# Filling the experts' slot rows in 26 small transfers instead of six large ones

### Which function is being tuned?

```python
x = x + L0_xattn(layernorm(x), ctx, ...)     # 16 heads of 16
x = x + L0_moe(layernorm(x), ...)            # top 2 of 8 experts, relu, H = 1024
x = x + L1_xattn(layernorm(x), ctx, ...)
x = x + L1_fp4_ffn(layernorm(x), ...)        # w_down(silu(gate) * up), blocks of 16
```

### Which lines change?

The tiles are cut into 13 stretches of three instead of three stretches of 13. Each entry of the list of fills is now a single transfer (one stretch, one of the two halves t) and there are 26 entries. ScalarE issues one entry ahead of exponential 4 of a group, in the first 26 of the 32 groups; it used to issue two transfers ahead of exponential 0 of batches 0, 6 and 7. The bytes and the semaphore's final count for the fills follow from the same lists.

```diff
                 if name == "E":
-                    if background and args == (0, 0) and b in (0, B - 2, B - 1):
-                        for dst, src, done in background[max(0, b - B + 3)]:
+                    if args[1] == UNITS // 2 and b * G + args[0] < len(background):
+                        for dst, src, done in background[b * G + args[0]]:
                             nc.scalar.dma_start(dst, src).then_inc(done, 16)
                     exponentials(b, *args)
...
-FILLS = 3
+FILLS = 13
 assert SLOT_TILES % FILLS == 0
...
             third = SLOT_TILES // FILLS
             fill = [[(rows[t][:, n * third:(n + 1) * third, :],
-                      nowhere[:, t, :].unsqueeze(1).broadcast_to([P, third, ZW]), filler) for t in range(ST)]
-                    for n in range(FILLS)]
+                      nowhere[:, t, :].unsqueeze(1).broadcast_to([P, third, ZW]), filler)]
+                    for n in range(FILLS) for t in range(ST)]
```

### Where does the old version spend its time?

How to read it: one execution, slowest core, us unless ns; L and a number is a source line. 1 busy time by engine, 2 the same in 40 slices (tenths; PEclk the granted TensorE clock), 3 DMA queues, 4 the chain that set the end, 5 groups by cost and what they waited for, 6 DMA issues and landing times. The chain is left out here.

```text
span 2029.9 us, 32833 instructions
## 1 busy us (share of the span) xinstructions
PE 1711.4 (84%) x11268; PEld 1200.8 (59%) x11268; DVE 1582.6 (78%) x2646; ACT 1188.2 (59%) x1774; POOL 780.5 (38%) x605
## 2 busy tenths in 40 slices
PE   2999999999480159999999991799999999489997
PEld 1434444444270159999999991344444444289997
DVE  4768888888428158999999984588888888489995
ACT  2457777766320057777777761277777767355653
POOL 3222223330006656777777763211212220035453
PEclk9779999999755579999999995699999999789998
DMA  5734444464022467777777754544444441200000
GB/s 155 208 96 116 123 120 125 116 180 116 6 80 100 180 218 218 217 217 219 221 217 218 221 164 118 148 121 122 119 122 125 117 114 48 88 6 17 21 21 21
DMA packets 180357, 262.96 MB, mean 130 GB/s; under 512 B 19488, under 2 KB 115232, under 8 KB 180256
## 3 DMA queue, kind: packets, MB, share of 16 engines
q1 hardware_dynamic: 155872, 232.65, 39.5%
q0 software_dynamic: 14304, 18.69, 4.4%
q10 hardware_dynamic: 10080, 10.30, 1.9%
HBM read 168.90 MB, written 92.16 MB: 129 GB/s over the span
## 5 line engine op out<-in xcount | busy, mean ns | idle before, releaser
L547 DVE TENSOR_REDUCE mx_l<-side_bank_l 128x1 f32<-128x512 f32 x1024 | 653.2, 684 | 140.9 <-PE side_bank_l L638 129.7
L473 ACT ACTIVATE probs_l<-s_bank_l 128x1024 f32<-128x1024 f32 x512 | 503.0, 1023 | 131.8 <-PE s_bank_l L629 127.5
L638 PE MATMUL side_bank_l<-ks_l,qs_l 48*128 48x512 f32 x1024 | 389.5, 484 | 29.0 <-DMA ks_l<-rowsK_l 25.5
L638 PEld LDWEIGHTS side_bank_l<-ks_l,qs_l 48*128 48x128 f32 x1024 | 169.4, 192 | 300.1 <-DVE mx_l L547 169.1
L629 PE MATMUL s_bank_l<-qs_l,ks_l 49*128 49x512 f32 x1024 | 272.6, 444 | 7.2 <-DMA qs_l<-mrow_l 5.8
L647 PE MATMUL o_bank_l<-probs_l,v_ones_l 128*32 128x512 f32 x2048 | 276.4, 613 | 0.1
L1601 POOL TENSOR_TENSOR e_w_lo<-e_w_raw,e_w_hi 128x512 fp32r<-128x512 f32 x152 | 227.7, 1653 | 16.7 <-ACT e_w_hi L1647 14.7
L1695 DVE TENSOR_TENSOR e_w_lo<-e_w_raw,e_w_hi 128x512 fp32r<-128x512 f32 x160 | 202.3, 1267 | 38.8 <-ACT e_w_hi L1647 38.8
L1647 ACT ACTIVATE e_w_hi<-e_w_raw 128x512 fp32r<-128x512 f32 x312 | 193.7, 623 | 45.0 <-DMA e_w_raw<-w_dram 44.1
L1659 ACT ACTIVATE e_h_bank<-e_h_bank,e_b 128x256 f32<-128x256 f32 x312 | 139.0, 445 | 109.7 <-PE e_h_bank L1746 109.3
L1744 PE MATMUL e_h_bank<-e_zT_hi,e_w_hi 128*128 128x256 f32 x624 | 179.5, 288 | 1.6 <-DVE e_zT_lo L1700 1.5
(11 more groups left out here) (235 smaller groups left out, 3582.8 us busy)
## 6 DMA issues: line engine op xcount, KB each, us to landing
e_w_raw<-w_dram SPq DMA_DIRECT2D x78, 1024.0 KB, 8.3
qs_l<-rowsQ_l SPq DMA_DIRECT2D x128, 192.0 KB, 3.5
ks_l<-rowsK_l SPq DMA_DIRECT2D x128, 192.0 KB, 4.4
rowsK_l<-k_hi_l SPq DMA_DIRECT2D x64, 256.0 KB
rowsQ_l<-q_hi_l SPq DMA_DIRECT2D x64, 256.0 KB
z_rows<-nowhere ACTq DMA_DIRECT2D x6, 1677.0 KB, 13.9
e_z<-z_rows SPq DMA_DIRECT2D x39, 258.0 KB, 2.7
rowsK_l<-k_lo_l SPq DMA_DIRECT2D x32, 256.0 KB
```

The lines of the kernel that those rows point to most:

```text
L473: nc.scalar.activation(probs[:, kt, 2 * pl:2 * pl + 2, :], s_bank[u % 2][:, :, :], ACT.Exp, scale=SCALE).then_inc(over("E"), 1)
L547: nc.vector.tensor_reduce(mx[:, g, at:at + 1], bank_of["X", (g, j), b][:, :], AX_X, ALU.max).then_inc(over("RX"), 1)
L638: nc.tensor.matmul(bank_for(b, "X", g, j)[:, :], qs[rows_of, 2 * g + pl, t * P:(t + 1) * P], ks[rows_of, 2 * g + pl, :], start=True, stop= ...
```

### How fast was the old version?

| | before |
|---|---|
| time, median of 3 | 2024.49 us (2022.72 to 2025.29) |
| the profiled execution's own time | 2031.72 us |
| its span | 2029.9 us |
| PE busy | 1711.4 us (84%) |
| DVE busy | 1582.6 us (78%) |
| ACT busy | 1188.2 us (59%) |
| z_rows<-nowhere, issued on ACT's queue | 6 transfers of 1677.0 KB |
| first and last of them issued | 72.0 and 476.7 us |

### What did the forecast say?

The prediction took large fills to cost 17.5 us through late maxima loads that stall TensorE and lower its clock. Less 5 us for issues, 12.5 us off 2024.5 gave 2012 us, 8 in 10 between 2004 and 2024.

### What happened to the run time?

Slower: a run takes 1.2% more time than it did.

| | before | after |
|---|---|---|
| median | 2024.89 us (4 runs) | 2052.52 us (4 runs, 2050.29 to 2054.84) |
| ratio | | 1.0125, interval 1.0108 to 1.0143 |
| the profiled execution's own time | 2031.72 us | 2053.71 us |
| first attention, from the first to the last load of maxima | 509.5 - 67.0 = 442.5 us | 529.2 - 65.9 = 463.3 us |
| second attention, the same | 424.1 us | 427.6 us |

The kernel became 27.6 us slower, where 12.5 us faster was forecast. In the two traced executions, which differ by 22.0 us, 20.8 us lie in the first attention, where the change acts.

The account below looks back on a forecast made before the run.

Parts of the forecast that it names:

- 387 KB in the middle of a group, so no spread should be 4 us late: First attention: cutting each transfer to 387 KB mid-group should leave no spread 4 us late, recovering 17.5 us.
- the chain of cause: First attention: fills delay a q_lo spread about 4 us, SyncE's maxima load waits behind it, TensorE waits 6.5 us.
- The old loss at 100:140: First attention, 100:140: 33 reduces where 48 fit, with a lowered clock after the stall; 12.5 us lost.
- small fills nudging the maxima past their slack: First attention: small fills might still make the maxima late, so less comes off; no size or chance of its own.
- The size of the old loss: First attention: 12.5 us in 100:140 and 5 us in 440:470, together 17.5 us to be recovered.
- The price of the issues: ScalarE's queue, first attention: 0.2 us for each of 26 groups, 5 us charged as an estimate.
- its way to a slower kernel, 2033 us: 26 issues each delay an exponential 1.0 us, all passed on by TensorE: 8.5 us slower; chance of slower 0.08.

### Why was the prediction wrong?

**The main cause.** The small fills put one wait of 2.7 to 4.6 us for a load of maxima into each of batches 1 to 6: six waits, 21.0 us, against two waits, 5.8 us, before. With the fills left exactly where the change puts them and only that load issued ahead of the next batch's second spread of keys, the kernel took 2014.5 us instead of 2052.5 and the waits were gone. The first attention, from its first to its last load of maxima, took 425.8 us instead of 463.3. Of these 37.5 us, 21.0 are the waits. The granted clock fell behind each of the six: it read 0.75 and 0.91 in the two 10 us windows from 280 to 300 us, where the kernel with the swap read 1.00. Busy time at a lowered clock adds up to about 14 us behind the waits, an estimate from windows of 5 us. Another 3.5 us of the same kind lie in 80:90, ahead of the first wait (0.65 against 1.00). They are not shown to come of the change: the kernel with tiny transfers in place of the fills had no wait and read 0.63 there.

**The step that failed: "387 KB in the middle of a group, so no spread should be 4 us late".** Taken by its words it came true, but it did not remove the loss. The prediction took the harm to go with the delay of a single spread and didn't look at what the new places collide with. Exponential 4 of group 0 comes just when SyncE issues the first spread of the next batch's queries. In one batch of the trace, the next load of rows then started 8.2 us after the spread's last issue instead of 5.9, and in the other batches too it was 7.2 to 8.6 us up to the last fill, where the kernel before had two late ones (9.5 and 10.2) among spreads of mostly 5.6 to 6.0. Exponential 4 of group 1 comes with the keys' spread, right ahead of the maxima's load, and adds to it. With the fill of group 0 alone moved to group 3 the waits were 2.3 us and the kernel took 2022.6 us; with that of group 1 alone moved, 7.1 us and 2030.8 us. (Both sums of waits are from the fastest of ten executions.) Neither fill alone explains the 21.0 us; together they use up a slack that the prediction called little and yet took to be enough. With tiny transfers issued at the same places the spreads' waits fell from 98.5 to 74.4 us in all and TensorE waited no more, so the bytes make the delay and not the issues.

The Trainium skill, in DMA: Bandwidth & Descriptors, section "Issuing engines are not separate DMA queues", says that transfers started by different engines run on the same 16 DMA engines and interleave there. The trace agrees: fills on ScalarE's queue made SyncE's spreads late, by the 8.2 against 5.9 us above.

**What held: the chain of cause.** The prediction said that the old fills cost through a late spread, a late load of maxima and the clock after it. With that load alone taken ahead in the kernel before, the first attention lost 16.4 us in the traced executions, and the waits went from 5.8 to 0.5 us. The old loss at 100:140 did vanish with the change (49 reduces for 33). The sum was wrong because the same chain came back six times. The prediction did name this, as small fills nudging the maxima past their slack, but only as something that makes the gain smaller and without a price. Six waits at the loss it had itself worked out for one, 17.5 / 2, would have been 52 us.

**The size of the old loss was read from one execution, and it was too high.** The 17.5 us come from the trace of an execution of 2031.7 us, and the forecast took them off the median of 2024.5. By the medians the maxima's load taken ahead gained only 5.3 us in the kernel before (2020.6 to 2015.3 us). The changed kernel with the same swap lay 11.4 us below the kernel before that was timed beside it (2025.9 to 2014.5 us). So even with no wait and no charge for issues, 2024.5 - 17.5 = 2007 us was not to be had: with the waits gone the two kernels took 2014.5 and 2015.3 us, near 2031.7 - 17.5 = 2014.2. This put the forecast too low, but it did not turn its sign.

**The price of the issues was too high.** The prediction charged 5 us for 26 issues, and its way to a slower kernel, 2033 us, was ScalarE held up by them. Each took 0.38 us. With the load of maxima taken ahead, the first attention took 425.8 us with 26 small fills and 426.1 us with six large ones, so the added issues cost nothing that shows. With 26 tiny transfers issued in the same places and the real ones put off to the end, it took 428.9 us. The outcome fell on the slower side, but not by that way.

**The clock.** In the kernel before, the wait of 3.1 us in 100:110 was followed by 20 us at a granted clock of 0.50, that is 1.2 GHz (windows: us, busy and matmuls, clock, DMA share, GB/s):

```profile
110.00:120.00 10.00, 10.00 (x37) 0.50 0.22 64
120.00:130.00 10.00, 10.00 (x39) 0.50 0.38 94
```

The change had 66 and 60 matmuls in these windows at a clock of 1.00. Its own waits brought less time at the lower clock each: 0.75 and 0.91 in the two windows from 280 to 300 us, around the one that ended at 286 us. The Trainium skill, in TensorE: Matmul & The Clock Gate, section "HAM oscillation — how this bites in real kernels", describes a kernel in which each pass waits for its data and starts again at the lower clock. The trace shows the same pattern with one wait for each of six batches. A wait does not always do it: with the fill of group 1 moved, five waits of 0.4 to 1.8 us left the clock at 1.00, and one of 1.3 us was followed by 0.87.

### What carries over to other kernels?

Background transfers cost by what they meet, and not by their size alone: cutting one burst into many pieces at a fixed place of a loop repeats its collision in every turn, so lay the new issue times over the timeline of the critical queue first. Where a queue issues in order, put the small load that an engine waits for ahead of the bulk transfer that nobody needs yet; here this swap of two words was worth 38 us in the changed kernel and with it small and large fills gave the same first attention (425.8 and 426.1 us). Take a loss that was read from a trace off the time of the traced execution, and not off the median, which here was 7 us lower. When a loss is worked out for one event, count how often the new kernel can have that event.

### What did the runs show of the hardware that was not expected?

- The cost of an issue depended on what was issued around it, and didn't follow the size. Single fills of 387 KB took 0.38 us each of ScalarE's queue, and transfers of three rows in their place mostly 0.66 us; 26 fills in a row took 31.85 us (1.2 us each) and held the engine's next exponential for 30.88 us; two beside a spread took 2.82 us.
- A wait of some 3 us cost TensorE more than itself: 21.0 us of waits came with about 14 us of full-speed time lost at the lower clock in the change, and 5.8 us of waits with 16.4 us in all in the traced execution of the kernel before.
- With one of the two fills moved, the waits were 2.3 or 7.1 us (in the fastest of ten executions each); with both in place they were 21.0 us.
